# Four-part centring inside two attention slots, a token sum by matmul, and a last output group in two halves

## What was changed

Four edits.

- Centring w2T: in place of one pass over 20 rows of 128 at the end of slot 2, two passes over 5 rows each in slot 2 and two in slot 3, issued behind `row_end` and ahead of `added("c")`. The first reader waits for five centrings instead of three.
- The token sum of the last group: TensorE computes it as x^T k_rstd + 1^T k_bias (four matmuls with one moving column) from the rows, the inverse deviations and the shifts, so that it needs neither `ff_normed` nor `ff_turn` nor `ff_copy` of that group. These stand behind the product with Wr now. VectorE's sum over the groups covers seven columns, ahead of `ff_shift`; `split_tokens(2)` moves behind the pick.
- The first two matmuls of a block of the hidden layer wait for the hi part of W1 alone; only the third waits for the lo part.
- The last group: blocks 5 and 6 make their lo parts on VectorE; group 2's statistics move to v = 5, its scaling to v = 7 and its sum into the last group's ending. The last group's result is copied, transposed (banks 7 and 5), normalised, added and written in two halves of two tiles.

```diff
+HALF_NE = NE // 2
+CENTRE_IN = {2: (slice(0, HALF_NE), slice(HALF_NE, 2 * HALF_NE)),
+             3: (slice(2 * HALF_NE, 3 * HALF_NE), slice(3 * HALF_NE, 4 * HALF_NE))}
...
+        def lower_on_dve(g, v):
+            return v % RS == RS - 1 or (g == NI - 1 and v > RS)
... SyncE
-            for g in range(NI):
+            for g in range(NI - 1):
                 sp.wait_ge(x_final, g + 1)
                 sp.dma_start(out_dram[:, IT * g:IT * g + IT, :], x[:, IT * g:IT * g + IT, :]).then_inc(out_done, 16)
+            for h in range(2):
+                sp.wait_ge(x_final, NI + h)
+                rows = slice(NT - IT + GT * h, NT - IT + GT * h + GT)
+                sp.dma_start(out_dram[:, rows, :], x[:, rows, :]).then_inc(out_done, 16)
... TensorE
             y_parts(NG - 1)
-            ff_turn(NG - 1)
+            pe.wait_ge(k_rstd_ready, 2 * NG)
+            for k in range(GT):
+                pe.matmul(bank[1][:, 0:1], x[:, NT - GT + k, :], k_rstd[:, k:k + 1], start=(k == 0), stop=False)
+            pe.wait_ge(k_bias_ready, NG)
+            for k in range(GT):
+                ins = pe.matmul(bank[1][:, 0:1], ones[:], k_bias[:, k:k + 1], start=False, stop=(k == GT - 1))
+            ins.then_inc(pool_filled, 1)
             pe.wait_ge(wr_scaled, 1)
             pe.wait_ge(pooled_ready, 1)
-            pe.matmul(bank[0][0:1, 0:E1], pooled[:], Wr[:], start=True, stop=True).then_inc(lg_filled, 1)
+            pe.matmul(bank[0][0:1, 0:E1], pooled[:, 1:2], Wr[:], start=True, stop=True).then_inc(lg_filled, 1)
+            ff_turn(NG - 1)
...
-                    pe.wait_ge(w1s_split_ready, v // NF + 1)
+                    pe.wait_ge(w1s_step, v // NF + 1)
...
+                    pe.wait_ge(w1s_split_ready, v // NF + 1)
                     pe.matmul(bank[v % RS][:], w1s_lo[:, w[0], w[1]], x_hi, start=False,
...
-            out_turn(NI - 1)
+            for h in range(2):
+                pe.wait_ge(out_T_ready, NI + h)
+                for k in range(GT):
+                    ins = pe.transpose(bank[LAST_OUT[h]][:, k * P:(k + 1) * P],
+                                       out_T[:, (GT * h + k) * P:(GT * h + k + 1) * P], ident[:])
+                ins.then_inc(out_filled, 1)
... VectorE
                 if t >= 0:
                     row_end(t)
+                for rows in CENTRE_IN.get(s, ()):
+                    centre(w2T[:].rearrange("p e m d -> p (e m) d")[:, rows], HALF_NE)
                 if not first and not last:
                     added("c", C_sb)
...
-                elif s == 2:
-                    centre(w2T[:].rearrange("p e m d -> p (e m) d"), 2 * NE)
...
+            dve.tensor_reduce(pooled[:, 0:1], pool_part[:, 0:NG - 1], AX.X, ALU.add).then_inc(pool_step, 1)
             ff_shift(NG - 1)
-            split_tokens(2)
-            dve.wait_ge(ffT_ready, NG)
...
-            dve.tensor_reduce(pooled[:], pool_part[:], AX.X, ALU.add).then_inc(pooled_ready, 1)
+            dve.wait_ge(pool_filled, 1)
+            dve.tensor_tensor(pooled[:, 1:2], bank[1][:, 0:1], pooled[:, 0:1], ALU.add).then_inc(pooled_ready, 1)
...
+            split_tokens(2)
             split_tokens(NI - 1)
...
+            last_stats(0)
+            final_sum(NI - 2)
+            last_stats(1)
+            last_rows(0)
+            last_rows(1)
```

More of the change, by code:

```diff
@@ L479, in sandwich, with lower_count @@
         NV = 2 * NF
+        def lower_on_dve(g, v):
+            return v % RS == RS - 1 or (g == NI - 1 and v > RS)
+        def lower_count(g, v):
+            blocks = [(a, b) for a in range(NI) for b in range(NV) if (a, b) <= (g, v)]
+            return sum(lower_on_dve(a, b) == lower_on_dve(g, v) for a, b in blocks)
         def wait_hidden_split(eng, g, v):
@@ L795, in hidden_group @@
                         result_rstd(NG + g - 1)
-                    if v % RS != RS - 1:
+                    if not lower_on_dve(g, v):
                         pool.wait_ge(hg_hi_ready, g * NV + (v + 1))
@@ L802, in _ @@
                 hidden_group(g)
-            result_rstd(NG + NI - 1)
+            for h in range(2):
+                k = slice(GT * h, GT * h + GT)
+                pool.wait_ge(r_var_ready, NG + NI + h)
+                pool.tensor_tensor(r_rstd[:, k], r_var[:, k], neg_half[:, k], ALU.pow).then_inc(r_rstd_ready, 1)
         @block.tensor
@@ L1409, in ff_copy @@
                 act.wait_ge(ffT_filled, g + 1)
-                act.activation(group_T(g), bank[tail_banks(g)[2]][:, 0:G], ACT.Copy,
-                               accum_out=pool_part[:, g:g + 1]).then_inc(ffT_ready, 1)
+                if g < NG - 1:
+                    act.activation(group_T(g), bank[tail_banks(g)[2]][:, 0:G], ACT.Copy,
+                                   accum_out=pool_part[:, g:g + 1]).then_inc(ffT_ready, 1)
+                else:
+                    act.activation(group_T(g), bank[tail_banks(g)[2]][:, 0:G], ACT.Copy).then_inc(ffT_ready, 1)
             def expert_group(g):
@@ L1514, in _ @@
                 hidden_group(g, g - 1)
-            result_copy(NI - 1)
+            act.wait_ge(yv_done, NI * NV)
+            act.wait_ge(out_filled, NI - 1)
+            for h in range(2):
+                cols = slice(G * h, G * h + G)
+                act.activation(out_T[:, cols], bank[4][:, cols], ACT.Identity, bias=b2c[:, 0:1]).then_inc(out_T_ready, 1)
         @block.vector
@@ L2031, in hidden_group @@
                             dve.tensor_copy(b2c[:], bank[7][:, 0:1]).then_inc(wb_ready, 1)
-                    if before is not None:
+                    if g == NI - 1:
+                        if v == 5:
+                            final_stats(before, Steps(dve, ff_step, before * 2))
+                        elif v == 7:
+                            dve.wait_ge(r_rstd_ready, NG + before + 1)
+                            final_scaled(before, range(IT))
+                    elif before is not None:
                         if v == 4:
@@ L2047, in _, with last_stats, last_rows @@
                 hidden_group(g, g - 1)
-            final_stats(NI - 1, Steps(dve, ff_step, (NI - 1) * 2))
-            dve.wait_ge(r_rstd_ready, NG + NI)
-            final_scaled(NI - 1, range(IT))
-            final_sum(NI - 1)
+            last_steps = Steps(dve, ff_step, (NI - 1) * 2)
+            def last_stats(h):
+                dve.wait_ge(out_filled, NI + h)
+                tiles = range(GT * h, GT * h + GT)
+                for k in tiles:
+                    ins = dve.bn_stats(r_stats[:, k, :], bank[LAST_OUT[h]][:, (k % GT) * P:(k % GT + 1) * P])
+                last_steps.mark(ins)
+                last_steps.wait()
+                for k in tiles:
+                    ins = dve.bn_aggr(r_mv[:, k, :], r_stats[:, k, :])
+                last_steps.mark(ins)
+                last_steps.wait()
+                dve.tensor_scalar(r_var[:, GT * h:GT * h + GT], r_mv[:, GT * h:GT * h + GT, 1], EPS, None,
+                                  ALU.add).then_inc(r_var_ready, 1)
+            def last_rows(h):
+                dve.wait_ge(r_rstd_ready, NG + NI + h)
+                for k in range(GT * h, GT * h + GT):
+                    ins = dve.tensor_scalar(r_val[:, k, :], bank[LAST_OUT[h]][:, (k % GT) * P:(k % GT + 1) * P],
+                                            r_mv[:, k, 0:1], r_rstd[:, k:k + 1], ALU.subtract, ALU.mult)
+                last_steps.mark(ins)
+                last_steps.wait()
+                rows = x[:, NT - IT + GT * h:NT - IT + GT * h + GT, :]
+                dve.tensor_tensor(rows, rows, r_val[:, GT * h:GT * h + GT, :], ALU.add).then_inc(x_final, 1)
+            last_stats(0)
[3 more added lines that the diff above has]
+            last_rows(1)
 def kernel(**inputs):
```

19 lines of the change are left out of this document (9 added, 10 removed).

## What the kernel has to compute

```
x = x + _layernorm(_L0_attn_ref(_layernorm(x), W_q, W_k, W_v, W_o))     # 16 heads, second-order linear attention
x = x + _layernorm(_L0_ffn_ref(_layernorm(x), router_w, ..., w1, w3, w2, sw1, sw3, sw2))  # 8 experts, top 2 per token, 2 shared
x = x + _layernorm(_L1_attn_ref(_layernorm(x), A_log, W_delta, ...))    # selective scan over time
x = x + _layernorm(_L1_ffn_ref(_layernorm(x), Wr, W1, b1, W2, b2))      # 8 experts, top 2 for the whole sequence

# in _L0_ffn_ref, each expert:   silu(x @ w1.T) * (x @ w3.T) @ w2.T
# in _L1_ffn_ref:
pooled = x.mean(axis=1)                 # mean over all 2048 tokens
logits = pooled @ Wr
top_scores, top_idx = jax.lax.top_k(logits, K)          # K = 2 of 8 experts
weights = jax.nn.softmax(top_scores, axis=-1)
...                                     # h = gelu(x @ W1 + b1), y = h @ W2 + b2 of the two, weighted sum
```

## Baseline

| | before |
|---|---|
| median of 3 runs | 709.9 us |
| the profiled execution | 707.29 us |
| its span | 705.5 us |
| PE / DVE / ACT / POOL busy | 90% / 72% / 48% / 46% of the span |
| granted clock, mean | 0.955 |
| chain that ended last | PE 76%, DVE 13%, issue 4%, DMA 2%, POOL 2%, ACT 2% |

### One profiled run, no edit

The page is one execution under the profiler, slowest core; times in us unless marked ns, Lnnn a source line. Parts: engine busy times, 40 slices in busy tenths (PEclk is TensorE's granted clock), DMA queues, the critical chain, the costliest instruction groups (busy, mean ns, idle before and its releaser), DMA issues.

```text
span 705.5 us, 18004 instructions
## 1 busy us (share of the span) xinstructions
PE 632.1 (90%) x6980; PEld 563.4 (80%) x6980; DVE 504.8 (72%) x1373; ACT 342.0 (48%) x787; POOL 325.8 (46%) x328
## 2 busy tenths in 40 slices
PE   4999799999999999999999999999996876446994
PEld 4898699889989988998999899989994774324772
DVE  6576576377757875787578667866787789967786
ACT  3533434663566275637563755475544346332541
POOL 2144001152297228723961486158616636542773
PEclk9999899999999999999999999999999897776998
DMA  9500000432044105410650035014501703401011
GB/s 307 156 17 6 12 2 6 102 79 60 1 138 101 38 1 138 105 33 6 133 121 15 23 116 134 3 37 103 136 1 35 238 0 77 164 1 60 1 31 30
DMA packets 35129, 48.86 MB, mean 69 GB/s; under 512 B 3810, under 2 KB 16740, under 8 KB 34660
## 3 DMA queue, kind: packets, MB, share of 16 engines
q1 hardware_dynamic: 35044, 47.71, 25.4%
HBM read 42.20 MB, written 1.31 MB: 62 GB/s over the span
## 4 chain that ended last, share of the span: by engine, by line
PE 76%; DVE 13%; issue 4%; DMA 2%; POOL 2%; ACT 2%; SPq 0%; POOLq 0%; DVEq 0%; ACTq 0%
PE bank L1061 9%; PE bank L1115 5%; PE bank L1117 5%; PE bank L1116 5%; PE bank L886 4%; PE bank L877 4%; PE bank L905 4%; PE bank L990 4%; PE bank L1022 4%; PE bank L920 4%; PE bank L863 4%; PE bank L849 4%; PE bank L928 4%; PE bank L895 3%; PE bank L896 2%
## 5 line engine op out<-in xcount | busy, mean ns | idle before, releaser
L1322 ACT ACTIVATE arena<-bank 128x512 f32<-128x512 f32 x222 | 122.7, 596 | 87.2 <-PE bank L897 38.1
L1421 ACT ACTIVATE arena<-bank 128x256 f32<-128x256 f32 x160 | 61.6, 385 | 125.3 <-PE bank L1117 125.3
L1115 PE MATMUL bank<-arena_r,weights_r 128*128 128x256 f32 x320 | 98.3, 307 | 4.7 <-DVE arena L1795 2.7
L1826 DVE TENSOR_TENSOR arena<-bank,mask 128x512 f32<-128x512 f32 x128 | 79.4, 682 | 20.9 <-PE bank L920 18.3
L1795 DVE TENSOR_TENSOR arena<-bank,arena 128x256 f32<-128x256 f32 x160 | 65.9, 422 | 38.1 <-ACT arena L1421 36.3
L1117 PE MATMUL bank<-arena_r,weights_r 128*128 128x256 f32 x320 | 90.9, 284 | 0.0
L1116 PE MATMUL bank<-arena_r,weights_r 128*128 128x256 f32 x320 | 90.8, 284 | 0.0
L1061 PE MATMUL bank<-w2T,arena 128*128 128x128 f32 x640 | 85.1, 276 | 0.1
L1061 PEld LDWEIGHTS bank<-w2T,arena 128*128 128x128 f32 x640 | 78.4, 192 | 0.8 <-DVE arena L1795 0.5
L1626 DVE TENSOR_TENSOR_SCAN hs<-bank,state,drive 128x256 f32<-128x256 f32 x96 | 66.5, 734 | 10.1 <-ACT bank L1266 7.8
L659 POOL TENSOR_TENSOR drive<-dx,bc_ring 128x512 f32<-128x512 f32 x48 | 61.4, 1279 | 17.1 <-DMA bc_ring<-bc_rows 16.5
(11 more groups left out here) (214 smaller groups left out, 1385.5 us busy)
## 6 DMA issues: line engine op xcount, KB each, us to landing
bc_ring<-bc_rows SPq DMA_DIRECT2D x48, 512.0 KB, 5.3
arena<-bc_rows SPq DMA_DIRECT2D x16, 512.0 KB, 9.8
arena<-arena SPq DMA_DIRECT2D x32, 128.0 KB, 5.3
x<-x_dram SPq DMA_DIRECT2D x4, 256.0 KB, 7.5
weights<-w1T_dram SPq DMA_DIRECT2D x1, 1024.0 KB, 6.2
weights<-w3T_dram SPq DMA_DIRECT2D x1, 1024.0 KB, 8.5
w2T<-w2T_dram SPq DMA_DIRECT2D x1, 1024.0 KB, 10.7
arena<-W_dram SPq DMA_DIRECT2D x4, 256.0 KB, 2.8
```

The source lines that it names most:

```text
L1115: pe.matmul(ab, w_hi[:, e, part_m], xg_hi, start=True, stop=False)
L1322: act.activation(dst, bank[bank_of(job)][:], ACT.Copy).then_inc(drained[bank_of(job)], 1)
L1421: act.activation(sil[:, m, :], bank[2 * m][:, 0:G], ACT.Silu).then_inc(sil_ready, 1)
L1826: dve.tensor_tensor(dst, bank[bank_of(job)][:], mask[:], ALU.mult)\
```

## A guess before measuring

TensorE was taken to bound most of the span, with edits elsewhere counting only where it waits. Gains of 7.2 + 0.3 + 0.6 + 0.6 + 0.6 = 9.3 us from the 709.9 median gave 700.6 us, range 697.5 to 705.0.

## Measured

Run time went down by 1.5%.

The changed kernel takes 700.99 us (median of 4, 699.59 to 701.14) where the kernel before, measured beside it, takes 711.49 us (709.64 to 713.73): a ratio of 0.985, interval 0.981 to 0.989. The forecast was 700.6 us in a range of 697.5 to 705.0. The profiled execution took 701.14 us, with a span of 699.3 us and a mean granted clock of 0.957. A second timing (e9, five rounds) gave 700.47 against 709.60 us, 0.987 (0.984 to 0.990).

A forecast was written before the change was run, and what follows sets the result against it.

The forecast's parts named there:

- Centring: Slots 2 and 3: four hidden parts remove TensorE's 4.86 us pause and 2.39 us at lower clock; 7.2 us gained.
- slot 2's cover of 1.5 us: VectorE idle time left ahead of slot 2's drain of c after two centring parts: 1.5 us; slot 3 had 3.
- Token sum: At the pick: eight load and matmul pairs at the lower clock, 1.93 us, replace rows, transposes and copy; 0.3 us gained.
- The lo part of W1: First hidden blocks: TensorE starts after W1's cast, not the subtraction, 0.72 us earlier; counted as 0.6 because of block 1.
- The last group: Blocks 5 to 7: lo parts on VectorE let block 7's last product start at 695.05, not 695.65; 0.6 us gained.
- The ending: From TensorE's last matmul to VectorE's last sum: two halves take 0.6 us less than 6.19 us.
- The last transfer: Final output transfer, half as large: between nothing and 0.2 us gained, taken as nothing.
- The clock stayed up in slot 3: Rival: another short wait in slot 3 keeps the lower clock; centring brings 4.9, sum 7.0, 702.9 us; chance 0.11.
- VectorE does set the pace of the last blocks and of the ending: Rival, last four blocks: three VectorE casts each lose one GpSimd instruction, 3.9 us; sum 5.4, 704.5 us; chance 0.07.
- More gain: Rival: higher clock at the pick, up to 1.5 us in parts 2 and 3, 0.6 in 4; 698.5 us; chance 0.09.
- The slower rival: Centring parts not hidden in slots 2 and 3 beyond 5.36 us in slot 2: 12.4 us cost, 713.0 us; chance 0.03.

The follow-up runs named there:

- e9: The changed kernel again, nothing edited, timed in five rounds: 700.47 us against 709.60 for the kernel before, ratio 0.987.
- e1: The kernel before the change once more, nothing edited: 710.82 us.
- e4: The changed kernel with the centring turned back to one piece at the end of slot 2: 707.19 us against 709.41 for before, ratio 0.997.
- e3: The kernel before with only the centring in four parts: 702.87 us against 709.41 for before, ratio 0.992.
- e5: The changed kernel with every part of the centring done twice: 702.8 us against 709.86 for before, ratio 0.990.
- e7: e6 plus unused identity matmuls on TensorE, 24 ahead of the token sum and 12 behind the pick: 698.84 us, ratio 0.985 to before.
- e11: The changed kernel with the lo parts of the last group's blocks 5 and 6 back on GpSimd: 702.56 us in one execution.
- e10: e7 with 29 identity matmuls ahead and six more between the pick and the weights' broadcast: 699.27 us, ratio 0.986 to before.
- e6: The changed kernel with a shorter last token sum and group 2's sum ahead of the ending's first statistics: 700.27 us, ratio 0.987 to before.
- e2: The changed kernel once more, nothing edited: 701.32 us.
- e8: e7 plus eight identity matmuls ahead of the first transposes and five behind each of the last scan group's first six state sums: 701.83 us, ratio 0.988.

## Review

### Why the prediction was right, and where it wasn't

- **Centring, 7.2 us.** 7.25 in the first pair of traces, 6.7 and 6.8 by the two other executions with the pause (e1, e4); e3 alone 6.5 by medians. The comparison of slot 2 with slot 3 carried it, since it priced the pause and the lower clock together. The part's 1.9 us held (3.80 for two), and slot 2's cover of 1.5 us was 1.7. Slot 3's wasn't the 3 us forecast but 1.7: the 6.86 us of the earlier trace rows were themselves stretched by the low clock that the change removes. TensorE's k products and transposes, which stand ahead of the drain of c, took 3.50 us there (76.15 to 79.65) and 2.29 us now (72.14 to 74.43), while VectorE's own work ahead of its wait took 1.9 us in both. Cover must be read at the clock that will hold afterwards, and it is more than idle time: e5 found another 1.1 to 1.5 us of reserve, so that "if that cover were gone, the overrun would delay the drain of c and the masks behind it, and TensorE with them" held only beyond it.
- **Token sum, 0.3 us.** 0.36. Eight pairs took 1.86 us where 1.93 were counted, at a granted clock of 0.50 as assumed. The load's time follows the clock: in the records a load takes 0.33 us at the lower level (637 us) and 0.19 at the higher (683 us), and a pair here 0.23 against 0.14 us. From one load's start to the next it is 0.21 us in the changed kernel and 0.11 in e7. The Trainium skill ("TensorE: Matmul & The Clock Gate", section "LDWEIGHTS (loading the stationary operand)") puts 128 columns at 128 / 1.2 = 107 ns; e7's spacing at a granted clock of 1.00 agrees, and at 0.50 it is twice that. So the row of 0.25 us a pair, which decided in the prediction, was right for the clock that held and not for every clock.
- **The lo part of W1, 0.6 us: the step that failed.** It measured 0.72, the whole of the subtraction's way. The prediction cut it for block 1, whose matmuls "stand behind L1192, which waits for b2 and moves by 0.3 only". They do stand behind it, but it didn't wait for b2: it starts 1.55 us after block 0's first matmul in both traces (638.26 - 636.71, and 642.90 - 641.35 in the earlier trace rows). Nor did block 1 fall behind: its Gelu starts 1.74 us after block 0's cast in both (640.89 - 639.15; 645.52 - 643.78). The earlier trace rows showed no idle time ahead of L1192, and an instruction without idle time ahead waits for its neighbour, not for a transfer. So what moved with W1's hi part was all three matmuls, L1192 and block 1 behind them, and the term was 0.7 and not 0.6.
- **The last group, 0.6 us.** 0.58, with the cast of block 5 at 1.11 us where 1.1 was forecast and the others at 0.43. The ending of the cast 0.29 us behind GpSimd's instruction (686.02 against 685.73) agrees with the 0.27 used. e11 adds what the prediction didn't say: the statistics' move makes the lo parts' move necessary.
- **The ending, 0.6 us.** 0.5. Up to half 0's rows the steps came as counted, 3.4 us behind the last matmul (694.79 - 691.39); from there to the last sum's end it took 2.28 us and not 2.2, and that is the missing tenth. The power of half 0 took 1.07 us beside group 2's sum and not the 0.80 taken for it, which cost nothing, since VectorE came 0.24 us after its end.
- **The last transfer, nothing.** 0.47 us. The trace groups the issues by size (operation, count, KB each, median us from issue to landing):

```profile
out_dram<-x SPq DMA_DIRECT2D x3, 256.0 KB, 2.3
out_dram<-x SPq DMA_DIRECT2D x2, 128.0 KB, 1.8
```

The bound of 0.2 was too tight; half the bytes save 0.5 us of 2.3. The Trainium skill ("DMA: Bandwidth & Descriptors", section "Anatomy of one DMA — SWDGE (gpsimd) path") adds to a fixed part the bytes over 436 GB/s, for GpSimd's queue: by that 128 KB less would be 0.30 us, an estimate. That would have been the better choice than nothing, and the measured value, on SyncE's queue, is above it.
- **The rivals.** The clock stayed up in slot 3 (1.00 in every window from 68 to 80 us). VectorE does set the pace of the last blocks and of the ending, as the forecast's own sums had it, but its casts lost one GpSimd instruction and not three (1.11, 0.43 and 0.42 us), so that rival's 3.9 us didn't come. "More gain" wanted a higher clock at the pick; it was 0.50, and e10 shows what having it is worth there: 0.60 us over e6 on the way to the index and 0.48 behind W1, less the 0.28 given back, 0.8 in all. The slower rival had its threshold too low: in slot 2 TensorE would first wait when the parts take some 6.6 us, an estimate from e5's numbers (3.80 + 1.70 + 1.11), not 5.36. Its price was not put to the test.

The sum was 9.3 and the steps measured 9.9; medians gave 9.1 (e9) to 10.5 (first timing). The misses are all small: 0.1 each at W1 and the ending, in opposite directions, and 0.5 at the transfer. That the forecast of 700.6 lies 0.4 us from the median is closer than it can claim, and in part luck: it was counted down from 709.9, the median of before then, while before took 711.49 beside the result and the gain was 1.2 us more than forecast there and 0.2 less in e9. Not explained are the differences between executions of one kernel beyond slot 0. In the first pair of traces they are 0.9 us in slots 4 to 15, of which 0.7 lie in the step around an idle stretch of 0.85 us at 136 us, and 1.0 us from the 16th copy of y to the last power: 0.7 between 549 and 555 us of before and 0.7 between 621 and 626, with 0.4 won in between.

### What to carry to other kernels

A long instruction that was put "between" two stages is best cut into parts that fit the same engine's idle time ahead of a drain, plus the time by which that drain comes early for its reader; its price is the pause and the stretch at the lower clock behind it, and a neighbouring stage without the pause shows both at once. Compare two traces by distances between landmarks, not by their spans. Statistics and the power that waits for them are moved together with what stands behind the power in its queue.

### What the runs showed of the hardware

- The moment at which TensorE first runs at the higher pace varies between executions of one kernel: wide matmuls at 14 us took 0.39 us in one execution and 0.63 in another, worth 1.6 to 2.2 us at the first copy of y.
- A pause of TensorE of 1.06 us left its matmuls at the full pace (e5). A pause of 4.86 us (slot 3 before) was followed by matmuls at the lower one, and so was one of 2.52 us (e11), from the third matmul on.
- The loads of a chain of small plain float32 matmuls started 0.11 us apart at a granted clock of 1.00 (e7) and 0.21 us at 0.50.
- A GpSimd power over 128x2 took 0.70 us alone and 1.07 beside a VectorE sum with two inputs in SBUF.
- TensorE showed idle stretches of 0.65 to 1.69 us that the trace puts down to no semaphore: at 135 to 137 us in four executions (after, e2, e6, e9), at 204 to 213 us in six, one of them of the kernel before (e1), and three times in e8; in five of the thirteen traces there are none.
